# Load order, column pieces and two engine orders changed together in a fused two-layer graph kernel

**Profile.** How to read it: one execution, slowest core, us unless ns; L and a number is a source line. 1 busy time by engine, 2 the same in 40 slices (tenths; PEclk the granted TensorE clock), 3 DMA queues, 4 the chain that set the end, 5 groups by cost and what they waited for, 6 DMA issues and landing times.

```text
span 144.9 us, 3832 instructions
## 1 busy us (share of the span) xinstructions
PE 129.6 (89%) x1558; PEld 116.9 (81%) x1558; DVE 103.3 (71%) x205; ACT 53.5 (37%) x158; POOL 76.8 (53%) x76
## 2 busy tenths in 40 slices
PE   5999958999997999999998897999699999999920
PEld 5899958998896999999987796778589998877810
DVE  0366628889999999869164999995894765755462
ACT  3111220446683510221110589997563300153210
POOL 6998589999101740000028665899969993100010
PEclk9999999999999999999999999999999999999995
DMA  5999999999999999999999999999500000000003
GB/s 115 265 295 288 339 344 344 344 350 345 350 345 349 347 344 348 344 345 347 345 350 346 346 349 347 348 351 344 180 3 5 7 0 0 5 0 0 0 0 109
DMA packets 36178, 34.71 MB, mean 240 GB/s; under 512 B 2984, under 2 KB 35952, under 8 KB 36160
## 3 DMA queue, kind: packets, MB, share of 16 engines
q1 hardware_dynamic: 17920, 17.37, 39.4%
q10 hardware_dynamic: 17696, 16.98, 37.9%
q0 software_dynamic: 544, 0.12, 0.5%
HBM read 34.06 MB, written 0.39 MB: 238 GB/s over the span
## 4 chain that ended last, share of the span: by engine, by line
DMA 28%; PE 22%; issue 16%; DVE 13%; ACT 10%; ACTq 8%; POOLq 0%; POOL 0%; DVEq 0%
DMA raw<-in_L_gnn_wv 9%; DMA raw<-in_L_gnn_wk 9%; DVE wt L623 8%; PE misc L1005 8%; PE acc L901 7%; DMA raw<-in_L_gnn_wo 7%; ACTq L300 4%; ACT apart L507 4%; ACTq L315 3%; DMA x_nodes<-in_x 3%; ACT late L510 2%; PE acc L1050 1%; PE misc L868 1%; PE wide L915 1%; ACT kT L483 1%
## 5 line engine op out<-in xcount | busy, mean ns | idle before, releaser
L623 DVE STREAM_TRANSPOSE wt<-raw 128x1024 f32<-128x1024 f32 x56 | 65.9, 1217 | 18.4 <-DMA raw<-in_L_gnn_wq 7.8
L433 POOL TENSOR_TENSOR wa_prod<-gat_w_sb,gat_a_all 128x1024 f32<-128x1024 f32 x14 | 30.4, 2184 | 29.6 <-DMA gat_w_sb<-in_L_gnn_W 22.9
L901 PE MATMUL acc<-xT,wt 128*64 128x96 f32 (+1 forms) x576 | 41.1, 263 | 3.6 <-DVE wt L623 3.6
L901 PEld LDWEIGHTS acc<-xT,wt 128*64 128x64 f32 (+1 forms) x576 | 39.1, 160 | 6.1 <-issue 5.2
L501 ACT ACTIVATE wa_prod<-wa_prod 128x1024 f32<-128x1024 f32 x14 | 14.7, 1051 | 10.7 <-DVE wt L623 5.6
L915 PE MATMUL wide<-wt,vT 128*96 128x256 f32 x64 | 14.5, 380 | 1.0 <-DVE wt L623 1.0
L901 PE MATMUL acc<-qT,wt 128*64 128x96 f32 (+1 forms) x192 | 13.2, 257 | 1.2 <-DVE wt L623 1.0
L901 PEld LDWEIGHTS acc<-qT,wt 128*64 128x64 f32 (+1 forms) x192 | 12.6, 155 | 1.7 <-issue 1.2
L915 PEld LDWEIGHTS wide<-wt,vT 128*96 128x96 f32 x64 | 10.1, 163 | 4.0 <-issue 1.1
L901 PE MATMUL acc<-kT,wt 128*64 128x96 f32 (+1 forms) x192 | 13.1, 257 | 0.0
L901 PEld LDWEIGHTS acc<-kT,wt 128*64 128x64 f32 (+1 forms) x192 | 12.7, 155 | 0.2
(11 more groups left out here) (170 smaller groups left out, 164.2 us busy)
## 6 DMA issues: line engine op xcount, KB each, us to landing
raw<-in_L_gnn_wk SPq DMA_DIRECT2D x8, 256.0 KB, 12.6
raw<-in_L_gnn_wk ACTq DMA_DIRECT2D x8, 256.0 KB, 12.1
raw<-in_L_gnn_wiq SPq DMA_DIRECT2D x8, 256.0 KB, 11.8
raw<-in_L_gnn_wiq ACTq DMA_DIRECT2D x8, 256.0 KB, 10.7
raw<-in_L_gnn_wik SPq DMA_DIRECT2D x8, 256.0 KB, 11.0
raw<-in_L_gnn_wik ACTq DMA_DIRECT2D x8, 256.0 KB, 10.3
gat_w_sb<-in_L_gnn_W SPq DMA_DIRECT2D x8, 256.0 KB, 12.0
gat_w_sb<-in_L_gnn_W ACTq DMA_DIRECT2D x8, 256.0 KB, 12.7
```

The source lines that it names most:

```text
L433: nc.gpsimd.tensor_tensor(wa_prod[:, turn % 2, :], w_cols[:, k, :], gat_a_all[:, side, :], ALU.mult).then_inc(wa_prod_ready, 1)
L623: nc.vector.transpose(o, i).then_inc(wt_ready, 1)
L901: last = nc.tensor.matmul(acc[turn % 2][c:c + cols, j * N:(j + 1) * N], wt[:, slot, at:at + cols], rhs[:, k, :], start=(k == 0), stop=(k = ...
```

**Starting point.**

| what | value |
|---|---|
| median of 3 runs | 146.15 us (145.77 to 146.67) |
| profiled execution, its own time | 146.67 us |
| its span in the trace | 144.9 us |
| TensorE busy | 129.6 us, 89% |
| VectorE busy | 103.3 us, 71% |
| ScalarE busy | 53.5 us, 37% |
| GpSimd busy | 76.8 us, 53% |
| moved by DMA | 34.71 MB |
| granted TensorE clock, mean | 0.986 |

**Computes.**

```
q, k, v    = x @ wq.T + bq,  x @ wk.T + bk,  x @ wv.T + bv
q2, k2, v2 = q @ wiq.T + biq, k @ wik.T + bik, v @ wiv.T + biv   # 16 heads of 64
attn       = softmax(q2 k2' / 8 + mask(src, dst, edge_type))
x1         = layernorm(x + (attn v2) @ wo.T + bo)
h          = x1 @ W;  al, ar = h @ a_l, h @ a_r
e          = exp(-leaky_relu(al[src] + ar[dst], 0.1))
out        = layernorm(x1 + elu(segment_sum(e * h[dst]) / (segment_sum(e) + 1e-5)))
```

**Modification.** The pieces of 64 and 128 columns alternate with the half j of a tile instead of with the tile. ScalarE issues its half of tile 5 ahead of the bias copy and not after tile 0, and the places of tiles 6 to 10 move up in the list. ScalarE's sums of GpSimd's turns are placed one turn later. VectorE makes its two products with a ahead of the evacuation of oT's second half and not behind it. The projection's pieces stay at 64 columns.

```diff
     PE_COLS = (64, 128)
-    PROJECT_COLS = 64
...
-    LOADS_AT = {0: (5,), 1: (6,), 2: (7,), 3: (8, 9), 4: (10, 11), 5: (12,), 6: (13,), 7: (14,), 9: (15,), 10: (16,),
+    LOADS_AT = {0: (6,), 1: (7,), 2: (8,), 3: (9, 10), 4: (11,), 5: (12,), 6: (13,), 7: (14,), 9: (15,), 10: (16,),
                 12: (17,), 13: (18,), 14: (19,), 15: (20,), 16: (21, 22), 17: (23,), 18: (24,)}
...
-            for tile in range(3, NRAW - 1):
+            for tile in range(3, NRAW):
                 load(act, tile, ODD_BANDS)
             act.wait_ge(bias_psum, 1)
...
-                if tile in (16, 17):
-                    add_up((tile - 16,))
+                if tile == 17:
+                    add_up((0,))
                 if tile == 18:
                     exps(0)
-                    add_up((2,))
+                    add_up((1,))
             exps(2)
             load(act, T_WO + 1, ODD_BANDS)
+            add_up((2,))
+            exps(1)
             add_up((3,))
-            exps(1)
-            add_up((4,))
             exps(3)
             load(act, T_WO + 2, ODD_BANDS)
-            add_up((5,))
+            add_up((4,))
             evacuate_probsT((0, 2))
             evacuate_v2(0)
             load(act, T_WO + 3, ODD_BANDS)
-            add_up((6, 7, 8))
+            add_up((5, 6, 7))
             evacuate_probsT((1, 3))
-            add_up((9,))
+            add_up((8,))
             evacuate_v2(1)
-            add_up(range(10, POOL_TURNS))
+            add_up(range(9, POOL_TURNS))
...
             divide_mix(1)
+            products_with_a((6, 7))
             evacuate_oT(1)
-            products_with_a((6, 7))
             residual_1(0)
...
-                m, slot, cols = matrix_of(tile), tile % NWT, PE_COLS[tile % 2]
+                m, slot = matrix_of(tile), tile % NWT
...
-                        for c in range(0, P, cols):
+                        for c in range(0, P, PE_COLS[j]):
                             at = k * TR + j * P + c
-                            last = nc.tensor.matmul(acc[turn % 2][c:c + cols, j * N:(j + 1) * N],
-                                                    wt[:, slot, at:at + cols], rhs[:, k, :],
+                            last = nc.tensor.matmul(acc[turn % 2][c:c + PE_COLS[j], j * N:(j + 1) * N],
+                                                    wt[:, slot, at:at + PE_COLS[j]], rhs[:, k, :],
                                                     start=(k == 0), stop=(k == KC - 1))
```

More of the change, by code:

```diff
@@ L1002, in project @@
                     for k in range(4 * g, 4 * g + 4):
-                        for c in range(0, P, PROJECT_COLS):
+                        for c in range(0, P, PE_COLS[0]):
                             at = k * TR + j * P + c
-                            last = nc.tensor.matmul(misc[2 + t // 2][c:c + PROJECT_COLS, i * N:(i + 1) * N],
-                                                    wt[:, tile % NWT, at:at + PROJECT_COLS], oT[:, k, :],
+                            last = nc.tensor.matmul(misc[2 + t // 2][c:c + PE_COLS[0], i * N:(i + 1) * N],
+                                                    wt[:, tile % NWT, at:at + PE_COLS[0]], oT[:, k, :],
                                                     start=(i == 0 and k == 0), stop=(k == KC - 1),
```

**After the run.** Run time went up by 0.74%.

| what | before | after |
|---|---|---|
| median of 7 runs | 146.15 us (145.74 to 146.67) | 147.14 us (146.89 to 147.97) |
| ratio to before | | 1.0074, 95% interval 1.0046 to 1.0101 |
| profiled execution, its own time | 146.67 us | 147.74 us |
| its span | 144.9 us | 146.0 us |
| TensorE busy | 129.6 us | 133.4 us |

The account below looks back on a forecast made before the run. The weight stream bounds the kernel up to about 103 us, then TensorE's order of work. From 146.15 us, +0.5 for the products, -0.1 at the start and -0.2 for tiles landing sooner gave about 146.3 us, range 145.1 to 147.1.

Parts of the forecast that it names:

- the one term that costs time: VectorE's order at the end: products ahead of oT's evacuation make it 0.5 us late, +0.5 us.
- some 3.4 us: VectorE's two products, 1.51 and 1.90 us with what lies between, to run from 110.3 to 113.7 us.
- VectorE's idle 2.91 us: VectorE's idle time ahead of the evacuation of oT, to 113.20 us, where the products were to go.
- The sums one turn later: Sums with GpSimd slide by a turn, some 1 to 3 us, into slack.
- The loads: ScalarE's half of tile 5 issued about 3 us sooner, at the start; worth 0.1 us.
- 0.2 us more for tiles that land sooner: Weight tiles that may land a little sooner, counted as -0.2 us.
- the queue still had work: Start, tile 5's issue: loads land in order 10 to 12 us after issue, so earlier issue gives only 0.1 us.
- slow early slices that lacked requests: Rival: earlier loads fill half the early slices' gap to 345 GB/s, about 1 us; 144.6 us; faster by over 1%: 0.13.
- tile 23: ScalarE issues it about 1 us sooner, into a queue with work; in the rival it gives some more.
- The column pieces: TensorE's tiles of 2.86 and 3.78 us each take about 3.3 us, same sum; zero.

**Why the prediction was wrong.**

The forecast was about 146.3 us, between 145.1 and 147.1, and most likely no difference of 1% either way. The median was 147.14 us, 0.74% slower by the ratio: still within 1%, but just above the range, and the slowdown is clear of the measurement's interval.

**The main cause of the outcome is the move of VectorE's two products with a ahead of the evacuation of oT's second half.** (A product is VectorE's multiplication of 128x1024 elements of W with the vector a; oT is the transposed attention output, which TensorE needs for the projection.) The prediction named this move as the one term that costs time. With this move alone the kernel before goes from 145.97 (in the runs beside it) to 147.48 us, ratio 1.0092 (1.0058 to 1.0126). With it alone taken back from the kernel after, 145.99 us remain, ratio 0.9983 (0.9962 to 1.0005). TensorE waits 1.50 us for oT in the profiled execution of the kernel after, and had no such wait.

**The step that failed is the size of that term.** The prediction said that the products, "some 3.4 us", would fit into VectorE's idle 2.91 us but for 0.5 us. It took their 1.51 and 1.90 us from the old place, where GpSimd ended its long products at 112.3 us and ran short sums beside them. In the new place GpSimd still multiplies 128x1024 elements, in turns of 2.0 to 2.4 us each where nothing holds them up, and the products take 1.78 and 2.90 us, 4.65 us with what lies between. That is 1.74 us more than the idle 2.91, and the stretch from the first transposes of the attention output to the first matmul that needs oT's second half grew by 1.65 us in the profiled executions. In the times the term is worth 1.2 to 1.5 us (147.14 against 145.99, and 147.48 against 145.97); whether the rest of the change gave back some tenths of that, the intervals don't show. With GpSimd held back in that stretch and the same order on VectorE the products took 1.20 and 1.23 us in one execution, and the wait was gone. So a product costs 1.2 us by itself, and even the old 1.51 and 1.90 us held waiting.

The ends of the records show the form of it: the engine that is held waits for the whole instruction of the other. VectorE's second product, started at 111.43 us, ended 1.09 us after GpSimd's turn ended at 113.24. With the products moved alone, the first took 1.20 us without a wait, and the second, which had nearly a whole turn of GpSimd ahead of it, 3.27. The Trainium skill says in "SBUF — State Buffer", section "Who interferes with whom": "A DVE instruction with two SBUF inputs contends with a GpSimd instruction that reads SBUF". The product reads w_cols and gat_a_all, both in SBUF, and so does GpSimd's multiplication. The Trainium skill's summary on the same page, "Summary: rules for kernel authors", says for such a pair that the second one to issue fully blocks until the first finishes. That the one held waits to the end the trace bears out; which one is held can't be read from the starts of the records, since with the products moved alone GpSimd's turn started at 109.52 us, 0.21 us ahead of the first product by its record, and it was GpSimd's record that grew, to 3.64 us.

**The sums one turn later: right to be in slack.** Moved alone they gave 146.04 us, ratio 0.9998 (0.9976 to 1.0020). They do push GpSimd's long products further back, the last one's end from 112.3 to 113.9 us when they are moved alone. But VectorE's products meet long turns without that too: moved alone, in the kernel before, they took 1.20 and 3.27 us.

**The loads: said to give 0.1 us, with 0.2 us more for tiles that land sooner.** The 0.2 us rest on no row. Moved alone the loads gave 145.82 us, ratio 0.9995 (0.9974 to 1.0017), which neither confirms 0.3 us nor excludes it. The reason given, that the queue still had work, is borne out: ScalarE's first piece of tile 5 was issued at 14.31 us and landed 10.8 us later in the kernel before, and with the loads moved alone it was issued at 10.82 us and landed 13.0 us later, so that of 3.5 us some 1.2 were left; between traces of the same kind, told apart below, at most 0.9 were. The rival, slow early slices that lacked requests, is not borne out: the fourth of 40 slices of the span moved 286 GB/s in one execution with the moved loads and 316 in another, and 288 and 315 in two without them. Its 144.6 us don't follow from its own terms either: 146.15 less 1 us for the loads and with the 0.5 us of the products is 145.65, and no row gives the last 1.05 us to tile 23. The 0.62 us by which the kernel after began its tail sooner in its profile isn't the change's, as far as these runs show. In eight profiled executions the tail began at 103.60 to 103.98 us where TensorE's first eight transposes took 1.54 us, and at 102.76 to 103.49 where they took 0.88 or 1.28, with moved loads and without in both groups. What makes the executions differ there stays open.

**The column pieces: said to cost nothing, and they cost nothing that shows,** ratio 0.9999 (0.9976 to 1.0023) when changed alone. Only the reason was a little off: a tile was to take 3.3 us on average as before, and takes 3.5, in all 70.3 us for twenty tiles where it was 67.4, at a full clock. TensorE's idle time ahead of these tiles took that up: it fell from 4.8 to 1.8 us. In the profiled execution of the kernel after TensorE had moreover a granted clock of 0.50 to 0.66, thus mostly at 1.2 and not at 2.4 GHz, from 22 to 30 us, and from then on had hardly a gap until 103 us. Before the clock fell TensorE was busy for 0.63 of the 2 us from 20 to 22; the kernel before was busy for 0.27 there and kept its full clock. It still began the tail no later than before. The slowdown doesn't need the low clock: the six executions of the kernel after with a mean clock of 0.990 to 0.995 took 147.17 to 147.97 us, all above the 146.15 before. The nine with 0.974 to 0.978 were quicker, 146.47 to 147.35, and the three with 0.963 or 0.964 took 147.74 to 147.96, so whether the low clock costs those three some tenths stays open.

**What to carry to other kernels.**

An idle stretch of VectorE is only as long as GpSimd leaves it: before work with two inputs from SBUF is moved into one, look at what GpSimd runs at that place, not at how long the instruction took at its old one. When the fill is longer than the gap and something waits behind it, the excess goes to the path nearly one for one (here 1.74 us too long, 1.65 us on the path); 3.4 us into 2.91 was a loss even by the old durations. And one profiled execution of each kernel can show half a microsecond that isn't the change's: the 0.62 us by which the tail started sooner went with the kind of execution that was profiled. Compare such starts over several traces, with the changed part and without.

**What the runs showed of the hardware.**

- A product of 128x1024 float32 from two SBUF tensors took VectorE 1.20 to 1.23 us beside an idle GpSimd and up to 3.27 us beside one that multiplies; GpSimd's own turn, 2.0 to 2.4 us otherwise, was stretched to as much as 3.64 us. The engines did not share in these traces: the one that was held ended 1.1 us (VectorE) or 1.9 to 2.2 us (GpSimd) after the other's instruction ended.
- A weight tile of 1 MB took TensorE 2.86 us in pieces of 64 columns (64 records) and 3.78 us in pieces of 128 (32 records); alternating the widths within a tile cost about 0.2 us a tile over the mean of the two (13.9 us for four tiles against 13.1).
- TensorE's first transposes took 1.54 us for eight records in four profiled executions and 0.88 or 1.28 us in four others, while the granted clock read 1.00 in all. In the first four the DMA then moved 286 to 289 GB/s in the slice from 10.9 to 14.5 us, in the others 312 to 317. What sets it wasn't tried.
